# Third and fourth layer on four batches side by side, mixed weights sent through DRAM

## The chip, the cores and the metric

The kernel runs on one core of a Trainium2 chip. The metric is the device time of one execution, in microseconds; a version is measured in several runs and its median is compared. All arithmetic is in fp32.

## The reference

`x` is 32 batches of 32 tokens with 128 features, `cond_8` gives each batch 8 numbers. Four residual layers follow one another:

```python
x = x + L0(x)   # x @ W_base.T + b, and 8 LoRA terms of rank 16, weighted by cond_8[b], times 2
x = x + L1(x)   # each batch: its 2 best of 8 experts (by cond_8), gelu(x @ gate) * (x @ up) @ down, width 512,
                # weighted by a softmax of the two; and one shared expert of the same form for all
x = x + L2(x)   # w[b] = sum over g of cond_8[b, g] * weight[g] * mask;  x[b] @ w[b].T + bias
x = x + L3(x)   # the best expert of 8 by cond_8[b]: silu(x @ up.T + bu) * (x @ gate.T + bg) @ down.T + bd, width 256
```

In L2 each batch has a 128x128 matrix of its own, a mixture of the same eight group weights. In L3 each batch picks one expert, with weights of 3 x 256 x 128 numbers and three biases.

## The kernel before, in words

The engines run lists written by hand (`block.sync`, `gpsimd`, `scalar`, `vector`, `tensor`), tied by semaphores; nothing plans the order. Features lie on the 128 partitions, the 1024 tokens on columns, batch by batch (32 columns each). All DMAs are issued by SP (lines 259 to 282).

**Front (to 37 us).** The inputs arrive in the order lead, constants, small, `l2w`, shared, eight experts. L0 is two halves of 512 tokens. DVE takes the two best experts of each batch and builds tables from them (lines 513 to 603): the batches are packed by expert into tiles of four batches (`GB`), 22 tiles for L1 (`N1`) and 14 for L3 (`N3`), and `tab_off`, `tab_e` hold each slot's column and each tile's expert. Meanwhile PE computes seven of the eight chunks of the shared expert (lines 801 to 811, products of 512 columns). `wpick` and `wrow` (lines 649, 650) give the weight of each slot and stand on DVE ahead of the first product of L1.

**Expert layer L1 (37 to 93 us).** For each tile POOL gathers four batches into `xg` (L311), DVE copies the expert's gate weights (`copy_gate`, L615) and ACT its up and down weights (L378) into `wt`, PE computes gate, up and down (L832, L838, L847, four products of 128 columns each), ACT the gelu (L391), DVE the product (`mult`, L622) and the weighted sum into `x2` (`add_blocks`, L637). Two tiles (`u` = 0, 1) alternate in 11 steps. The copies wait on `ex_there`, which SP raises as experts arrive.

**Third layer L2 (94.7 to 109 us).** For the first six batches (`QB`) the mixed matrix `wsum` is computed during the front: DVE masks the weights (`mw`, L541), ACT scales them (`terms`, L358), POOL adds them (L298, L301), PE uses them on L887. For the other 26, DVE scales the tokens instead (`xs`, L689), and PE adds up eight products per part (L897). One chunk of the shared expert is computed in between (L875, L876, L891). DVE writes `x3` (L697).

**Fourth layer L3 (109 to 127 us) and end.** The batches are gathered again into 14 tiles (`xg3`), each with its expert's weights in `l3w`, which SP loads by a table (L276) as soon as the tables stand. Per tile PE does `up_gate3` (L913, eight products) and `down3` (L922), ACT the silu (L446), DVE the product (L724) and the sum (L733); ACT spreads the result to its columns in `x4` (L454). One output DMA of 512 KB ends the kernel (L282).

Semaphore counts stand for the order: `past(engine, semaphore, n)` is a wait that is left out where `n` is 0. PE's loop of L3 in full:

```python
pe.wait_ge(in_l3, 16 * N3)
up_gate3(0)
for t in range(1, N3):
    up_gate3(t)
    down3(t - 1)
down3(N3 - 1)
```

Of the kernel before, what the change touches and what calls it, by code (L numbers as in the profile page):

```python
# [16 lines left out]
B, S, D, E, R = 32, 32, 128, 8, 16  # L17
# [4 lines left out]
GB = 4  # L22
# [3 lines left out]
N3 = (B + E * (GB - 1)) // GB  # L26
S1, S3 = N1 * GB, N3 * GB
# [4 lines left out]
BU3, BG3, BD3 = range(3 * I3, 3 * I3 + 2 * C3 + 1, C3)  # L32
W3 = BD3 + 1
ROW1 = 2 * GB + 4
LEVELS = E.bit_length() - 2
NK = B // GB


PARTS = (0, 6, 16, 28, B)
NQ, QB = len(PARTS) - 1, PARTS[1]  # L40
QT = S * max(hi - lo for lo, hi in zip(PARTS, PARTS[1:]))
NXS = 6
LATE = 2 * C1 - 1

# [17 lines left out]
SM, NSM = columns([("cond_er", B), ("cond_bc", E * B), ("b_base", 1), ("b_mix", 1)])  # L62
# [24 lines left out]
def build(nc, lead_d, cst_d, small_d, shared_d, l2w_d, expert_d, l3w_d, out_d):  # L87
# [7 lines left out]
    with ctx:  # L95
# [16 lines left out]
        l2w = sb("l2w_sb", [P, (E + 1) * P])  # L112
        exw = sb("expert_sb", [P, E, W1])
        l3w = sb("l3w_sb", [P, N3, W3])
# [10 lines left out]
        x3 = sb("x3", [P, NB * S])  # L125
        x4 = sb("x4", [P, NB * S])
# [5 lines left out]
        xg3 = sb("xg3", [P, N3, TT])  # L132
        ysum = [sb(f"ysum{u}", [P, TT]) for u in range(3)]
        mw = sb("mw", [P, E, P])
        terms = [sb(f"terms{n}", [P, E, P]) for n in range(2)]
        wsum = sb("wsum", [P, QB, P])
        xs = [sb(f"xs{n}", [P, QT]) for n in range(NXS)]
        zeros = sb("zeros", [P, HT // 2])

# [6 lines left out]
        sel = sb("sel", [B, 2, E])  # L146
# [12 lines left out]
        cnt = sb("cnt", [B, 2 * E])  # L159
        ctmp = sb("ctmp", [B, 2 * E, NK])  # L160
        nt = sb("nt", [B, 2, E])
        cumt = sb("cumt", [B, 2, E, E])
        cum = sb("cum", [B, 2, E])
        st = sb("st", [B, 2, E])
        st4 = sb("st4", [B, 2, E])
        pos = sb("pos", [B, 2, E])
        eq = sb("eq", [B, S1 + S3, E])
        mt = sb("mt", [B, S1 + S3])
        mb = sb("mb", [B, S1 + S3])
        offf = sb("offf", [1, S1 + S3])  # L170
        le = sb("le", [1, N1 + N3, E])
        ef = sb("ef", [1, N1 + N3])
        ec = sb("ec", [1, N1 + N3])
        tab_off = sb("tab_off", [1, S1 + S3], i32)
        tab_e = sb("tab_e", [1, N1 + N3], i32)
# [803 lines left out]
```

## Time and profile before

| | us |
|---|---|
| median of 3 runs | 137.99 (135.85, 137.99, 138.09) |
| the profiled execution's own time | 135.68 |
| its span, first to last instruction | 133.7 |
| TensorE busy | 123.5 |
| VectorE busy | 93.6 |
| ScalarE busy | 77.7 |
| GpSimd busy | 40.3 |

The span is what the trace covers; the execution's own time has 2.0 us more around it. PE is TensorE's products, PEld its weight loads, DVE VectorE, ACT ScalarE, POOL GpSimd. A busy share is an average over stages; the windows by stage and the chain of waits tell which engine sets the pace where.

### The profile page before, as it was taken

The numbers are of one execution on the slowest core, as the hardware profiler recorded it, in microseconds if no ns is written. First come the engines' busy times: TensorE is split into PE (matmuls) and PEld (weight loads), VectorE is DVE, ScalarE is ACT, GpSimd is POOL, SyncE is SP. The second block draws the span as 40 slices with busy tenths as digits, with TensorE's granted clock in tenths as the row PEclk, the third lists the DMA queues.
The fourth block names the chain that finished last, engine by engine and source line by source line (L and its number), as shares of the span: only waits on it lengthen the run. The fifth ranks groups of instructions, "written<-read, shape, count | busy, mean of one in ns | idle before, by whom it ended". The sixth has DMA issues, their size and how long they took to land.

```text
span 133.7 us, 3288 instructions
## 1 busy us (share of the span) xinstructions
PE 123.5 (92%) x830; PEld 100.8 (75%) x830; DVE 93.6 (70%) x277; ACT 77.7 (58%) x208; POOL 40.3 (30%) x161
## 2 busy tenths in 40 slices
PE   6899999999699999999999999999999979999940
PEld 5343434336599999999999999998676669999930
DVE  1675999979967676767575767675799647485860
ACT  3509988786636666676666676751600025687760
POOL 4003799349903211321132113200000037730000
PEclk9999999999999999999999999999999999999995
DMA  4999999129999910000000000000000000000003
GB/s 115 318 397 423 423 428 421 46 64 287 318 306 326 316 58 2 0 0 5 2 0 0 7 2 0 0 0 5 2 0 0 0 0 7 0 2 0 0 2 159
DMA packets 4098, 14.86 MB, mean 111 GB/s; under 512 B 464, under 2 KB 624, under 8 KB 4080
## 3 DMA queue, kind: packets, MB, share of 16 engines
q1 hardware_dynamic: 4080, 14.66, 29.9%
q8 instruction: 6, 0.10, 0.3%
q14 instruction: 12, 0.10, 0.3%
HBM read 14.13 MB, written 0.52 MB: 110 GB/s over the span
## 4 chain that ended last, share of the span: by engine, by line
PE 78%; DVE 10%; DMA 3%; issue 2%; DVEq 1%; ACT 1%; SPq 1%; ACTq 0%
PE py L847 15%; PE pu L838 13%; PE pg L832 13%; PE py L897 5%; PE pg L913 5%; PE pu L913 4%; PE py L922 4%; PE pm L897 3%; DMA lead_sb<-lead_dram 3%; PE pg L801 3%; PE pu L804 3%; PE py L811 2%; DVE wt L615 2%; DVE hb L554 2%; PE py L792 1%
## 5 line engine op out<-in xcount | busy, mean ns | idle before, releaser
L378 ACT COPY wt<-expert_sb 128x512 f32 x44 | 26.9, 617 | 16.5 <-PE pu L838 9.0
L311 POOL COPY xg<-x 128x32 f32 x88 | 14.5, 212 | 41.5 <-PE pu L838 37.7
L847 PE MATMUL py<-hb,wt 128*128 128x128 f32 x176 | 23.4, 276 | 0.4 <-DVE hb L622 0.4
L832 PE MATMUL pg<-xg,wt 128*128 128x128 f32 x176 | 23.3, 275 | 0.2 <-DVE wt L615 0.2
L838 PE MATMUL pu<-xg,wt 128*128 128x128 f32 x176 | 23.3, 275 | 0.0
L622 DVE TENSOR_TENSOR hb<-pu,gl 128x512 f32<-128x512 f32 x22 | 15.1, 691 | 10.2 <-PE pu L838 9.8
L832 PEld LDWEIGHTS pg<-xg,wt 128*128 128x128 f32 x176 | 21.4, 192 | 1.0 <-issue 1.0
L847 PEld LDWEIGHTS py<-hb,wt 128*128 128x128 f32 x176 | 21.4, 192 | 0.7 <-DVE hb L622 0.6
L637 DVE SCALAR_TENSOR_TENSOR x<-py,wslot,x 128x32 f32 x88 | 16.1, 244 | 8.1 <-PE py L847 8.0
L838 PEld LDWEIGHTS pu<-xg,wt 128*128 128x128 f32 x176 | 21.4, 192 | 0.0
L358 ACT ACTIVATE terms<-mw,small_sb 128x128 f32<-128x128 f32 x48 | 14.9, 390 | 4.0 <-DVE mw L541 3.4
L298 POOL TENSOR_TENSOR terms<-terms 128x512 f32<-128x512 f32 (+1 forms) x12 | 12.5, 1040 | 11.3 <-ACT terms L358 10.9
L391 ACT ACTIVATE gl<-pg 128x512 f32<-128x512 f32 x22 | 13.1, 598 | 4.3 <-PE pg L832 3.9
L334 POOL COPY xg<-x 128x32 f32 x48 | 7.7, 213 | 24.7 <-DVE x L697 22.5
L615 DVE COPY wt<-expert_sb 128x512 f32 x22 | 11.6, 531 | 0.4 <-issue 0.4
L724 DVE SCALAR_TENSOR_TENSOR hb<-pu,l3w_sb,gl 128x128 f32<-128x128 f32 x28 | 8.5, 347 | 4.1 <-PE pu L913 2.3
L446 ACT ACTIVATE gl<-pg,l3w_sb 128x128 f32<-128x128 f32 x28 | 8.7, 363 | 4.0 <-PE pg L913 3.8
L689 DVE TENSOR_TENSOR xs<-x,small_sb 128x320 f32<-128x320 f32 (+2 forms) x24 | 9.2, 441 | 1.2 <-PE py L897 1.1
L913 PE MATMUL pg<-xg,l3w_sb 128*128 128x128 f32 x56 | 8.6, 276 | 1.0 <-DVE xg L747 1.0
L922 PE MATMUL py<-hb,l3w_sb 128*128 128x128 f32 x56 | 8.8, 279 | 0.2 <-DVE hb L724 0.2
L913 PE MATMUL pu<-xg,l3w_sb 128*128 128x128 f32 x56 | 8.5, 275 | 0.0
L454 ACT COPY x<-ysum 128x32 f32 x48 | 6.8, 218 | 2.6 <-issue 2.5
(111 smaller groups left out, 145.3 us busy)
## 6 DMA issues: line engine op xcount, KB each, us to landing
expert_sb<-expert_dram SPq DMA_DIRECT2D x8, 768.0 KB, 12.9
l3w_sb<-l3w_dram SPq DMA_DIRECT2D x14, 386.5 KB, 4.1
shared_sb<-shared_dram SPq DMA_DIRECT2D x1, 768.0 KB, 7.3
l2w_sb<-l2w_dram SPq DMA_DIRECT2D x1, 576.0 KB, 5.8
out_dram<-x SPq DMA_DIRECT2D x1, 512.0 KB, 3.0
lead_sb<-lead_dram SPq DMA_DIRECT2D x1, 384.0 KB, 4.2
lead_sb<-lead_dram SPq DMA_DIRECT2D x1, 320.0 KB, 3.2
small_sb<-small_dram SPq DMA_DIRECT2D x1, 145.0 KB, 4.7
```

The source lines that it names most:

```text
L311: nc.gpsimd.tensor_copy(xg[u][:, j * S:(j + 1) * S], x1[:, ds(offs[u * GB + j], S)]).then_inc(xg_ready[u], 1)
L358: nc.scalar.activation(terms[b % 2][:, g, :], mw[:, g, :], ACT.Copy, scale=sm("cond_bc")[:, g * B + b:g * B + b + 1]).then_inc(terms_ready, 1)
L378: return nc.scalar.copy(wt[u][:, lo:lo + I1], exw[:, ds(e, 1), lo:lo + I1].rearrange("p o n -> p (o n)"))
L391: nc.scalar.activation(gl[u][:], pg[u][:], ACT.Gelu_apprx_tanh).then_inc(gelu_done[u], 1)
L615: V.tensor_copy(wt[u][:, 0:I1], exw[:, ds(e, 1), 0:I1].rearrange("p o n -> p (o n)")).then_inc(wg_ready[u], 1)
L622: V.tensor_tensor(hb[u][:], pu[u][:], gl[u][:], ALU.mult).then_inc(h_ready[u], 1)
L637: V.scalar_tensor_tensor(x2[:, ds(offs[j], S)], py[u][:, j * S:(j + 1) * S], wslot[:, s:s + 1], x2[:, ds(offs[j], S)], ALU.mult, ALU.add). ...
L832: last = mm(pg[u][:, c * TT:(c + 1) * TT], wt[u][:, c * P:(c + 1) * P], xg[u][:], start=True, stop=True)
L838: last = mm(pu[u][:, c * TT:(c + 1) * TT], wt[u][:, I1 + c * P:I1 + (c + 1) * P], xg[u][:], start=True, stop=True)
L847: last = mm(py[u][:, 0:TT], wt[u][:, 2 * I1 + c * P:2 * I1 + (c + 1) * P], hb[u][:, c * TT:(c + 1) * TT], start=(c == 0), stop=(c == C1 - 1))
L913: last = mm(result[:, c * TT:(c + 1) * TT], l3w[:, t, lo + c * P:lo + (c + 1) * P], xg3[:, t, :], start=True, stop=True)
L922: last = mm(py[u][:, 0:TT], l3w[:, t, 2 * I3 + c * P:2 * I3 + (c + 1) * P], hb[u][:, c * TT:(c + 1) * TT], start=(c == 0), stop=(c == C3 - 1))
```

## The change

L3 gathers no longer. Both last layers run over eight groups of four neighbouring batches (`NG`). In each group the four batches stand side by side on the output's partitions: batch `j` of a group gives rows `32 j` to `32 j + 31`, so a product has 32 output rows, and the weights are the moving side (512 columns for up and gate, 128 for down and for L2). The layers' values are turned between layouts on PE (`turn`, `turn_hidden`) against an identity.

L2's mixing becomes matrix products: the group weights lie on 128 partitions as (token group of 32, group g, four), masked by POOL, and `mix(n)`, put after four steps of L1's loop, runs eight products each of 32 rows against 32 columns by 512. DVE copies the result to `planes`, adding 1 on the diagonal (the residual), SP writes the planes to DRAM (`mix_dram`) and reads them back turned into `wmix`, one matrix per batch. `mw`, `terms`, `wsum`, `xs` go, and so do POOL's, ACT's and DVE's work for them.

L3's weights are loaded once per batch, 32 loads of 384 KB, in four parts of eight batches: the first early, the next after the mix into the same memory, the third and fourth over the experts of L1 when they have had their last use. The biases are loaded broadcast to 32 partitions, 32 loads of 80 KB. The expert of a batch comes from `tab_3`, and L3's half of the tables goes. `wpick` and `wrow` move up between the shared products. The masked weights' loads stand between experts 1 and 2, `l2w` no longer ahead of the shared weights. The output is written in eight parts of 64 KB, each when it is ready.

```diff
-        l3w = sb("l3w_sb", [P, N3, W3])
+        wide = sb("wide_sb", [P, 2 * P + 512 + 2 * GB])
...
+        arena = sb("arena", [P, B // 2 * W3])
+        early = B // 4 * W3
+        lm, mask = arena[:, early:early + QW], arena[:, early + QW:early + 2 * QW]
+        planes = arena[:, early + 2 * QW:]
+        late_w3 = exw[:].rearrange("p e n -> p (e n)")
+        wmix = sb("wmix", [P, B, P])
+        b3 = sb("b3", [P, NG, WB3])
+        def w3(b, lo, n):
+            home, at = (arena, b) if b < B // 2 else (late_w3, b - B // 2)
+            return home[:, at * W3 + lo:at * W3 + lo + n]
...
+        x3n, x3t = xg, hs
+        ug = [wt[u][:, 0:2 * I3] for u in range(2)]
+        sl = [wt[u][:, 2 * I3:3 * I3] for u in range(2)]
+        h3 = [wt[u][:, 3 * I3:4 * I3] for u in range(2)]
+        ht = [wt[u][:, 4 * I3:5 * I3] for u in range(2)]
...
-            sp.dma_start(l2w[:], l2w_d).then_inc(in_l2, 16)
             sp.dma_start(shw[:], shared_d).then_inc(in_sh, 16)
-            for e in range(E):
+            for e in range(2):
                 sp.dma_start(exw[:, e, :], expert_d[e]).then_inc(in_ex[e], 16)
-
-            for e in range(E):
-                sp.wait_ge(in_ex[e], 16)
+            sp.dma_start(lm, l2w_d).then_inc(in_l2, 16)
+            sp.dma_start(mask, mask_d).then_inc(in_l2, 16)
+            for e in range(2, E):
+                sp.dma_start(exw[:, e, :], expert_d[e]).then_inc(in_ex[e], 16)
+            sp.dma_start(wide[:], wide_d).then_inc(in_wide, 16)
...
+            def load_biases(part, e):
+                for n in range(B // 4):
+                    b = part * (B // 4) + n
+                    sp.dma_start(b3[b % GB * S:(b % GB + 1) * S, b // GB, :],
+                                 l3b_d[ds(e[n], 1)].rearrange("o p n -> p (o n)")).then_inc(in_b3, 16)
...
+            def load_weights(part, e):
+                for n in range(B // 4):
+                    b = part * (B // 4) + n
+                    sp.dma_start(w3(b, 0, W3), l3w_d[ds(e[n], 1)].rearrange("o p n -> p (o n)")
+                                 ).then_inc(in_w3[b // GB], 16)
...
+            def write_planes(pair_of_r):
+                sp.wait_ge(plane_ready, 4 * (pair_of_r + 1))
+                for r in range(2 * pair_of_r, 2 * pair_of_r + 2):
+                    for j in range(GB):
+                        t = r * S + j * TS
+                        sp.dma_start(mix_d[:, t:t + TS, :].rearrange("b t o -> b (t o)"),
+                                     planes[j * B:(j + 1) * B, r * QW:(r + 1) * QW]).then_inc(mix_out, 16)
+            def read_planes(pair_of_r):
+                sp.wait_ge(mix_out, 16 * 2 * GB * (pair_of_r + 1))
+                for r in range(2 * pair_of_r, 2 * pair_of_r + 2):
+                    rows = slice(r * S, (r + 1) * S)
+                    sp.dma_start(wmix[rows, :, :], mix_d[:, rows, :].rearrange("b t o -> t b o")).then_inc(in_mix, 16)
...
+            sp.wait_ge(tab3_ready, 1)
+            e = experts3(0)
+            load_weights(0, e)
+            for n in range(E):
+                sp.wait_ge(in_ex[n], 16)
                 sp.sem_inc(ex_there, 1)
...
-            for u in range(2):
-                sp.wait_ge(y3_spread[u], GB * LAST3)
-            sp.wait_ge(y3_added, 2 * GB)
-            sp.dma_start(out_d, x4[:, 0:T]).then_inc(out_sent, 16)
-            sp.wait_ge(out_sent, 16)
+            load_biases(0, e)
+            write_planes(0)
+            e = experts3(1)
+            load_biases(1, e)
+            read_planes(0)
+            write_planes(1)
+            e = experts3(2)
+            load_biases(2, e)
+            read_planes(1)
+            sp.wait_ge(mix_done, 2 * GB)
+            e = experts3(1)
+            load_weights(1, e)
+            e = experts3(3)
+            load_biases(3, e)
+            for part in range(2, 4):
+                e = experts3(part)
+                if part == 3:
+                    for u in range(2):
+                        sp.wait_ge(wg_ready[u], N1 // 2)
+                        sp.wait_ge(wu_ready[u], N1 // 2)
+                        sp.wait_ge(wd_ready[u], N1 // 2)
+                else:
+                    for u in range(2):
+                        tiles = (LAST_USE[GB - 1] - u) // 2 + 1
+                        sp.wait_ge(wg_ready[u], tiles)
+                        sp.wait_ge(wu_ready[u], tiles)
+                        sp.wait_ge(wd_ready[u], tiles)
+                load_weights(part, e)
+            for q in range(NG):
+                sp.wait_ge(x4_ready, q + 1)
+                sp.dma_start(out_d[q * P:(q + 1) * P, :], b3[:, q, 2 * I3:]).then_inc(out_sent, 16)
+            sp.wait_ge(out_sent, 16 * NG)
...
+            pool.wait_ge(in_l2, 16 * 2)
+            for c in range(2):
+                cols = slice(c * 512, (c + 1) * 512)
+                nc.gpsimd.tensor_tensor(lm[:, cols], lm[:, cols], mask[:, cols], ALU.mult).then_inc(masked, 1)
...
+            pool.wait_ge(in_b3, 16 * B)
+            for q in range(NG):
+                pool.wait_ge(x3n_ready, q + 1)
+                nc.gpsimd.tensor_tensor(b3[:, q, 2 * I3:], x3n[q % 2][:], b3[:, q, 2 * I3:], ALU.add).then_inc(x3b_ready, 1)
...
+            def turn(q):
+                act.wait_ge(x3t_done, q + 1)
+                nc.scalar.copy(x3t[:, q * P:(q + 1) * P], pm[q % 2][:, P:2 * P]).then_inc(x3t_ready, 1)
+            def silu(q):
+                act.wait_ge(ug_ready, q + 1)
+                past(act, h3_ready, max(q - 1, 0))
+                nc.scalar.activation(sl[q % 2], ug[q % 2][:, 0:I3], ACT.Silu).then_inc(silu_ready, 1)
+            def turn_hidden(q):
+                act.wait_ge(ht_done, q + 1)
+                past(act, y3_done, max(q - 1, 0))
+                nc.scalar.copy(ht[q % 2], pu[q % 2][:, 0:I3]).then_inc(ht_ready, 1)
+            turn(0)
+            for q in range(NG):
+                if q + 1 < NG:
+                    turn(q + 1)
+                if q:
+                    turn_hidden(q - 1)
+                silu(q)
+            turn_hidden(NG - 1)
...
+            V.tensor_copy(tab_3[:], pm[0][0:1, FIRST:FIRST + B]).then_inc(tab3_ready, 1)
...
+            link(V.tensor_tensor(wpick[:], eq[:], wd[:].unsqueeze(1).broadcast_to([B, S1, E]), ALU.mult))
             shared_mult(3)
-
...
+            V.tensor_reduce(wrow[:], wpick[:], AX, ALU.add).then_inc(wrow_ready, 1)
...
-            link(V.tensor_tensor(wpick[:], eq[:, 0:S1, :], wd[:].unsqueeze(1).broadcast_to([B, S1, E]), ALU.mult))
-            V.tensor_reduce(wrow[:], wpick[:], AX, ALU.add).then_inc(wrow_ready, 1)
...
+                if MIX <= i < MIX + GB:
+                    n = i - MIX
+                    dve.wait_ge(in_wide, 16)
+                    dve.wait_ge(mix_done, 2 * n + 2)
+                    for rr in range(2):
+                        r, half = n // 2 * 2 + rr, n % 2
+                        V.scalar_tensor_tensor(planes[:, r * QW + half * 512:r * QW + (half + 1) * 512], diag,
+                                               diag_at[:, 2 * r + half:2 * r + half + 1], pm[rr][:],
+                                               ALU.is_equal, ALU.add).then_inc(plane_ready, 1)
...
+            def keep_x3(q):
+                dve.wait_ge(x3_done, q + 1)
+                if q >= 2:
+                    dve.wait_ge(x3t_done, q - 1)
+                    dve.wait_ge(x3b_ready, q - 1)
+                V.tensor_tensor(x3n[q % 2][:], pm[q % 2][:, 0:P], b_mix, ALU.add).then_inc(x3n_ready, 1)
+            def add_bias3(q):
+                dve.wait_ge(ug_done, q + 1)
+                past(dve, h3_ready, max(q - 1, 0))
+                V.tensor_tensor(ug[q % 2], pg[q % 2][:], b3[:, q, 0:2 * I3], ALU.add).then_inc(ug_ready, 1)
+            def mult3(q):
+                dve.wait_ge(silu_ready, q + 1)
+                past(dve, ht_done, max(q - 1, 0))
+                V.tensor_tensor(h3[q % 2], sl[q % 2], ug[q % 2][:, I3:], ALU.mult).then_inc(h3_ready, 1)
+            def finish3(q):
+                dve.wait_ge(y3_done, q + 1)
+                dve.wait_ge(x3b_ready, q + 1)
+                V.tensor_tensor(b3[:, q, 2 * I3:], py[q % 2][:, 0:P], b3[:, q, 2 * I3:], ALU.add).then_inc(x4_ready, 1)
+            dve.wait_ge(in_wide, 16)
+            keep_x3(0)
             dve.wait_ge(sh_gelu, LATE + 1)
             dve.wait_ge(sh_u, LATE + 1)
-            dve.wait_ge(y_done[0], N1 // 2)
             V.tensor_tensor(hb[0][:], pu[0][:], gl[0][:], ALU.mult).then_inc(sh_h, 1)
...
+            keep_x3(1)
+            dve.wait_ge(sh_d, LATE + 1)
+            V.tensor_tensor(x2[:, HT:T], pg[1][:], x2[:, HT:T], ALU.add).then_inc(x2_ready, 1)
+            dve.wait_ge(in_b3, 16 * B)
+            for q in range(NG):
+                add_bias3(q)
+                if q + 2 < NG:
+                    keep_x3(q + 2)
+                if q >= 2:
+                    finish3(q - 2)
+                mult3(q)
+            finish3(NG - 2)
+            finish3(NG - 1)
...
+            mm(pm[0][0:B, RANK:RANK + E], k("tri"), sel[:], start=True, stop=True)
+            mm(pm[0][0:B, COUNT:COUNT + E], ones[:, 0:B], sel[:], start=True, stop=True)
+            mm(pm[0][0:1, FIRST:FIRST + B], topf[:, 0:1], k("eye"), start=True, stop=True).then_inc(rank_done, 1)
...
+            def slot_weights():
+                pe.wait_ge(wrow_ready, 1)
+                mm(pm[1][:, 0:S1], ones[:], wrow[:], start=True, stop=True).then_inc(wslot_done, 1)
+            def mix(n):
+                if n == 0:
+                    pe.wait_ge(in_small, 16)
+                    pe.wait_ge(masked, 2)
+                    pe.wait_ge(tabs_ready, TABLES)
+                    pe.wait_ge(wslot_ready, 1)
+                else:
+                    pe.wait_ge(plane_ready, 2 * n)
+                for j in range(GB):
+                    for rr in range(2):
+                        r, half = n // 2 * 2 + rr, n % 2
+                        rows = slice(r * S, (r + 1) * S)
+                        last = mm(pm[rr][j * B:(j + 1) * B, :], sm("cond_mix")[rows, j * B:(j + 1) * B],
+                                  lm[rows, half * 512:(half + 1) * 512], start=True, stop=True)
+                        if j == GB - 1:
+                            last.then_inc(mix_done, 1)
+            for i in range(LAST1):
+                gate_up(1, i)
+                if i == 0:
+                    slot_weights()
+                down(0, i)
+                gate_up(0, i + 1)
+                down(1, i)
+                if MIX <= i < MIX + GB:
+                    mix(i - MIX)
...
+            def project2(q):
+                if q >= 2:
+                    pe.wait_ge(x3t_ready, q - 1)
+                for j in range(GB):
+                    b = q * GB + j
+                    last = mm(pm[q % 2][j * S:(j + 1) * S, 0:P], x2[:, b * S:(b + 1) * S], wmix[:, b, :],
+                              start=True, stop=True)
+                last.then_inc(x3_done, 1)
+            def turn(q):
+                pe.wait_ge(x3n_ready, q + 1)
+                nc.tensor.transpose(pm[q % 2][:, P:2 * P], x3n[q % 2][:], eye).then_inc(x3t_done, 1)
+            def up_gate3(q):
+                pe.wait_ge(in_w3[q], 16 * GB)
+                pe.wait_ge(x3t_ready, q + 1)
+                past(pe, ug_ready, max(q - 1, 0))
+                for j in range(GB):
+                    b = q * GB + j
+                    last = mm(pg[q % 2][j * S:(j + 1) * S, :], x3t[:, b * S:(b + 1) * S], w3(b, 0, 2 * I3),
+                              start=True, stop=True)
+                last.then_inc(ug_done, 1)
+            def turn_hidden(q):
+                pe.wait_ge(h3_ready, q + 1)
+                past(pe, ht_ready, max(q - 1, 0))
+                for c in range(C3):
+                    last = nc.tensor.transpose(pu[q % 2][:, c * P:(c + 1) * P], h3[q % 2][:, c * P:(c + 1) * P], eye)
+                last.then_inc(ht_done, 1)
+            def down3(q):
+                pe.wait_ge(ht_ready, q + 1)
+                past(pe, x4_ready, max(q - 1, 0))
+                for c in range(C3):
+                    for j in range(GB):
+                        b = q * GB + j
+                        last = mm(py[q % 2][j * S:(j + 1) * S, 0:P], ht[q % 2][:, c * P + j * S:c * P + (j + 1) * S],
+                                  w3(b, 2 * I3 + c * P, P), start=(c == 0), stop=(c == C3 - 1))
+                last.then_inc(y3_done, 1)
+            pe.wait_ge(in_wide, 16)
+            pe.wait_ge(in_mix, 16 * GB)
+            pe.wait_ge(plane_ready, 2 * GB)
             for u in range(2):
                 pe.wait_ge(y_added[u], GB * (N1 // 2))
...
+            project2(0)
+            project2(1)
+            turn(0)
...
-            pe.wait_ge(in_l3, 16 * N3)
-            up_gate3(0)
-            for t in range(1, N3):
-                up_gate3(t)
-                down3(t - 1)
-            down3(N3 - 1)
+            pe.wait_ge(sh_gelu, LATE + 1)
+            for q in range(NG):
+                up_gate3(q)
+                if q + 1 < NG:
+                    if q == 0:
+                        pe.wait_ge(x2_ready, 3)
+                    turn(q + 1)
+                if q + 2 < NG:
+                    project2(q + 2)
+                if q >= 2:
+                    down3(q - 2)
+                if q >= 1:
+                    turn_hidden(q - 1)
+            down3(NG - 2)
+            turn_hidden(NG - 1)
+            down3(NG - 1)
```

## Rows read from the trace of the kernel before

**Rows 1.** The page: an engine's busy time and instructions; rate of the transfers in 40 slices.
```profile
PE 123.5 (92%) x830; PEld 100.8 (75%) x830; DVE 93.6 (70%) x277; ACT 77.7 (58%) x208; POOL 40.3 (30%) x161
...
GB/s 115 318 397 423 423 428 421 46 64 287 318 306 326 316 58 2 0 0 5 2 0 0 7 2 0 0 0 5 2 0 0 0 0 7 0 2 0 0 2 159
```

**Rows 2.** Windows: length, PE, PEld, DVE, ACT, POOL busy, clock, DMA share, GB/s.
```profile
11.00:29.20 18.20, 17.62 (x41) 7.28 (x42) 15.32 (x37) 15.92 (x50) 11.71 (x18) 1.00 0.73 299
29.20:37.10 7.90, 6.12 (x38) 4.24 (x36) 7.63 (x9) 5.25 (x11) 7.25 (x18) 1.00 0.90 289
37.10:92.97 55.87, 55.86 (x497) 55.73 (x498) 37.68 (x125) 35.43 (x58) 11.97 (x72) 1.00 0.18 60
...
94.69:109.10 14.41, 13.45 (x62) 9.39 (x61) 12.46 (x34) 1.73 (x6) 0.21 (x2) 1.00 0.00 0
109.10:127.20 18.10, 18.07 (x159) 17.90 (x160) 11.75 (x40) 12.25 (x65) 7.49 (x47) 1.00 0.01 2
127.20:133.70 6.50, 1.51 (x12) 1.16 (x10) 2.07 (x11) 2.23 (x14) 0.00 (x0) 0.77 0.21 83
```

**Rows 3.** Chain of waits in order of time: start, us, what.
```profile
8.93 0.06 PE pm L787 x2
...
24.01 0.33 PE pm L822 x2
24.34 1.06 PE pg L801 x2
25.40 0.86 PE pu L804 x2
...
33.92 1.34 DVE wpick L649
...
37.11 1.16 PE py L847 x8
38.27 0.89 PE pg L832 x8
...
95.95 0.94 PE pg L891 x2
```

**Rows 4.** Costliest groups: line, engine, operation, count, busy us, mean ns, idle before.
```profile
L847 PE MATMUL py<-hb,wt 128*128 128x128 f32 x176 | 23.4, 276 | 0.4 <-DVE hb L622 0.4
...
L622 DVE TENSOR_TENSOR hb<-pu,gl 128x512 f32<-128x512 f32 x22 | 15.1, 691 | 10.2 <-PE pu L838 9.8 <-issue 0.2
...
L298 POOL TENSOR_TENSOR terms<-terms 128x512 f32<-128x512 f32 (+1 forms) x12 | 12.5, 1040 | 11.3 <-ACT terms L358 10.9
...
L446 ACT ACTIVATE gl<-pg,l3w_sb 128x128 f32<-128x128 f32 x28 | 8.7, 363 | 4.0 <-PE pg L913 3.8
L724 DVE SCALAR_TENSOR_TENSOR hb<-pu,l3w_sb,gl 128x128 f32<-128x128 f32 x28 | 8.5, 347 | 4.1 <-PE pu L913 2.3 <-ACT gl L446 1.4
...
L733 DVE SCALAR_TENSOR_TENSOR ysum<-py,l3w_sb,xg 128x128 f32<-128x128 f32 x12 | 4.2, 348 | 2.8 <-ACT x L454 2.2
L301 POOL TENSOR_TENSOR wsum<-terms 128x128 f32<-128x128 f32 x6 | 4.1, 690 | 0.5
```

**Rows 5.** Line L615, DVE's gate copies: ns minimum, median, maximum; first and last start.
```profile
L615 DVE COPY wt<-expert_sb x22: 426/427/1412, 29.8 to 87.5; 128x512 f32 x22
```

**Rows 6.** DMA: packets, then issues by line with KB each, us to landing.
```profile
DMA packets 4098, 14.86 MB, mean 111 GB/s; under 512 B 464, under 2 KB 624, under 8 KB 4080
...
expert_sb<-expert_dram SPq DMA_DIRECT2D x8, 768.0 KB, 12.9
l3w_sb<-l3w_dram SPq DMA_DIRECT2D x14, 386.5 KB, 4.1
...
out_dram<-x SPq DMA_DIRECT2D x1, 512.0 KB, 3.0
...
cst_sb<-cst_dram SPq DMA_DIRECT2D x1, 54.8 KB, 2.9
```

**Rows 7.** Timeline of SP's DMA issues, the last one: start, us, line.
```profile
130.40 0.35 SPq L282 DMA_DIRECT2D out_dram<-x  x1
```

More of the change, by code:

```diff
@@ L31 @@
 W1 = 3 * I1
-BU3, BG3, BD3 = range(3 * I3, 3 * I3 + 2 * C3 + 1, C3)
-W3 = BD3 + 1
+W3 = 3 * I3
+WB3 = 2 * I3 + P
 ROW1 = 2 * GB + 4
-LEVELS = E.bit_length() - 2
 NK = B // GB
[L39 to L42, printed above, removed]
+NG = B // GB
+TS = S // GB
+QW = TS * D
 LATE = 2 * C1 - 1
+MIX = 1
 WARM = 3
@@ L429, in _ @@
             nc.scalar.activation(idle[:, 1:2], ones[:, 0:1], ACT.Silu)
-            offs = load(act, regs[0:2 * GB], slots(N1 // 2), TOKEN)
-            act.wait_ge(x3_ready, NQ)
-            act.wait_ge(pads_set, 3)
-            for u in range(2):
-                for j in range(GB // 2, GB):
-                    nc.scalar.copy(xg3[:, u, j * S:(j + 1) * S], x3[:, ds(offs[u * GB + j], S)]
-                                   ).then_inc(xg3_second, 1)
-            def silu(u, i):
-                act.wait_ge(up3_done[u], i + 1)
-                for c in range(C3):
-                    past(act, h3_ready[c][u], i)
-                    cols = slice(c * TT, (c + 1) * TT)
-                    nc.scalar.activation(gl[u][:, cols], pg[u][:, cols], ACT.Silu,
-                                         bias=l3w[:, ds(i * 2 + u, 1), BU3 + c:BU3 + c + 1].rearrange("p o n -> p (o n)")
-                                         ).then_inc(silu_done[c][u], 1)
@@ L518, in _ @@
             link(V.tensor_scalar(second[:], k("iota_e"), topf[:, 1:2], None, ALU.is_equal))
[L519 to L520 removed]
+            V.tensor_tensor(sel[:], first[:], second[:], ALU.add).then_inc(sel_ready, 1)
             dve.wait_ge(exp_done, 1)
@@ L536, in _ @@
                                        ALU.mult, ALU.mult).then_inc(hs_ready, 1)
-            dve.wait_ge(in_l2, 16)
-            for h in range(2):
-                some = slice(h * E // 2, (h + 1) * E // 2)
-                V.tensor_tensor(mw[:, some, :], l2w[:, 0:E * P].rearrange("p (g o) -> p g o", g=E)[:, some, :],
-                                l2w[:, E * P:].unsqueeze(1).broadcast_to([P, E // 2, P]), ALU.mult).then_inc(mw_ready, 1)
             for h in range(2):
@@ L711, in _ @@
-            offs = load(dve, regs[0:2 * GB], slots(N1 // 2), TOKEN)
-            finish_part(NQ - 1)
-            def bias3(u, i, at):
-                return l3w[:, ds(i * 2 + u, 1), at:at + 1].rearrange("p o n -> p (o n)")
-            def mult3(u, i):
-                past(dve, y3_done[u], i)
-                dve.wait_ge(gate3_done[u], i + 1)
-                for c in range(C3):
-                    dve.wait_ge(silu_done[c][u], i + 1)
-                    cols = slice(c * TT, (c + 1) * TT)
-                    V.scalar_tensor_tensor(hb[u][:, cols], pu[u][:, cols], bias3(u, i, BG3 + c), gl[u][:, cols],
-                                           ALU.add, ALU.mult).then_inc(h3_ready[c][u], 1)
@@ L860, in _ @@
             pe.wait_ge(x2_ready, 2)
-            gate_up(1, 0)
-            pe.wait_ge(wrow_ready, 1)
-            mm(pm[1][:, 0:S1], ones[:], wrow[:], start=True, stop=True).then_inc(wslot_done, 1)
-            down(0, 0)
-            gate_up(0, 1)
-            down(1, 0)
-            for i in range(1, LAST1):
-                step(i)
+            def slot_weights():
[26 more added lines that the diff above has]
+                    mix(i - MIX)
             gate_up(1, LAST1)
```

356 lines of the change are left out of this document (84 added, 272 removed).

## The prediction

> **What bounds the kernel now.** I read the busy shares first [rows 1]: TensorE is busy for 92% of the span, the next engine for 70%. The windows by stage [rows 2] say where: from 37.10 to 92.97 us (the expert layer) PE is busy 55.86 of 55.87 us, from 109.10 to 127.20 (fourth layer) 18.07 of 18.10, from 94.69 to 109.10 (third layer) 13.45 of 14.41. The granted clock is 1.00 in all three, the 2.4 GHz level. The chain of waits [rows 3] agrees: in the expert layer it is one PE group of 8 records and 0.89 us behind the other. Only from 29.20 to 37.10 is PE idle for long (6.12 busy of 7.90); there the chain runs through VectorE, `wpick` (1.34 us) among it. So the sum is one of PE time, plus the openings in which PE waits.
>
> One thing decides the rest. A product in fp32 is two records: 88 products on L847 are 176 [rows 4], the second on the same columns of the array. The step from record to record is 0.43 us at 512 columns (L804, 0.86 for two) and 0.11 at 128 (0.89 for eight) [rows 3].
>
> **Front: -2.6 us.** Removed: `mw` and 48 `terms` on ACT, 18 adds on POOL, half of the rank tables, and from the path `wpick` and `wrow`, which now lie beside PE's shared products. DVE's copies from L615 take 0.43 us, but up to 1.41 while POOL adds [rows 5]; POOL's added multiplies (two, some 1.0 us each) end before. PE idle from 11.00 to 37.10 is 0.58 + 1.78 = 2.36 us [rows 2]. The shared weights no longer queue behind the third layer's, which gives 0.4 more; a cast for `tab_3` takes back 0.15. I take 2.6 (between 1.5 and 2.8). SP now issues eight weight loads ahead of its `ex_there` signals: at 0.4 to 0.6 us each after about 14 us they end near 19, and the first waiter comes at 29. The two loads of 0.5 MB put ahead of expert 2 delay experts by some 2.5 us at the rate of the early stage; an expert took 12.9 us to land [rows 6], and expert 2 is needed after 40 us.
>
> **Expert layer: unchanged, 55.87 us, but for the mix.** `mix` adds 4 times 8 products of 512 columns to PE, which is the bound, so nothing hides them. Nothing in the trace has two products side by side, so I bound: at the top one after the other, 16 records x 0.43 = 6.9 us; at the bottom only what two records on one tile take, plus what it costs to start the others. The nearest row for that start is L787, 0.06 us for two small records [rows 3]: 2 x 0.43 + 7 x 0.06 = 1.28. To this comes a change of tile shape: L822, a product with one output row, takes 0.33 instead of 144/512 of 0.86, which is 0.24, and L801 behind it 1.06 instead of 0.86; together 0.29 us for going away and back. I take the bottom, 1.57 a mix, since the eight products share neither rows and columns of the array nor a bank slice: **+6.3 us** (top 4 x 7.2 = 28.7). The copies to `planes` are 2 x 0.69 us on DVE (price of L622); DVE has 37.68 of 55.87 us busy, so per pair of tiles 3.6 of 5.4 us, and it fits. Behind the wait for `mix_done` stands `mult(1, i + 1)`, which PE wants only after 1.78 us of gate and up products: no stall.
>
> **Third and fourth layer: -32.5 us, +24.7 us.** 14.41 + 18.10 us of windows go [rows 2]. In their place stand eight iterations. PE in one: `up_gate3` 2 x 0.43 + 3 x 0.06 = 1.04; `project2` 2 x 0.11 + 0.18 = 0.40; `down3` 4 x 0.11 + 0.18 = 0.62; three turns of 128 columns, between one record and two each, 0.11 to 0.22, say 0.50 in all; two excursions between tile shapes, 0.58. Sum 3.14, times 8 = 25.1 us. One after the other `up_gate3` is 3.44, `project2` 0.89 and `down3` 1.78, so the upper bound of an iteration is 7.2.
> Beside it, per iteration: DVE adds the bias at 128x512 (0.69), keeps x3 (0.35), finishes (0.35) and multiplies 256 columns (between 0.35 and 0.69, say 0.45), 1.85 us; ACT 0.36 + 0.45 + 0.45 = 1.3; POOL one add of 0.45 to 0.69 [rows 4]. All below 3.14. ACT holds `silu(q)` behind `turn_hidden(q - 1)`, DVE holds `add_bias3(q + 1)` behind `mult3(q)`; that loop (turn, copy, silu, product, hand-overs) is about 2.0 us, also below.
> The opening: after `project2(0)` come DVE, a turn and an ACT copy behind the Silu table, with the shared product of L891 (0.94 [rows 3]) in the gap: 1.6 us. The end: behind the last `up_gate3` stand add, silu, product, turn, copy, `down3`, finish with hand-overs, 3.9 us, against 3.2 now from 127.20 to the output's issue at 130.40 [rows 7]; of the 25.1 about 2.7 lie in it (two `down3`, two turns, their excursions). The last output is 64 KB; a load of 54.8 KB took 2.9 us to land, the 512 KB output 3.0 [rows 6]: nothing gained. So 25.1 - 2.7 + 0.7 + 1.6 = 24.7.
>
> **The transfers** grow from 14.9 [rows 6] to some 29 MB: 32 weight loads of 384 KB for 14, 32 bias loads, 2 MB out to DRAM and back. I cost them at nothing. From 37.10 to 92.97 the queues run at 18% [rows 2]; at 420 GB/s, the early rate [rows 1], the added 14 MB are 35 us. The last planes are complete near 67 us and wanted near 98. The tightest is the last quarter of the weights, which waits on SP for the last `wd_ready`, near 94: eight issues and 3.1 MB, 8 us, wanted by `up_gate3(6)` near 120, with 18 us to spare. If that cover failed, each us late would be one us of the end.
>
> **The sum:** 133.7 - 2.6 + 6.3 - 32.5 + 24.7 = 129.6 us of span. The profiled execution took 135.68 for 133.7, so 131.6. That stands against 135.68, and the runs shown have a median of 137.99 (135.85 to 138.09). Forecast 132.
>
> **A rule against the trace.** The trace shows fp32 as two records per product, in order. The Trainium skill, "TensorE: Matmul & The Clock Gate", section "Part 3: Packing small matmuls — row/col tiling", says that products on different tiles overlap (2.38 times for three tiles side by side, 10.6 for sixteen) and also that matmuls start and end strictly in program order. The first half is the bottom end above, the second half is the rival B; no row here shows either.
>
> **Rivals.**
> A, the forecast: 0.53. Its own range is 127 (turns of one record, excursions half as dear) to 138 (iterations of 3.9 us, a front gain of 1.5).
> B, only neighbours overlap: 0.20, **slower**. If records start in order, the second of product 1 waits for its first, and product 2 starts no earlier than that second: four products take 5 steps, not 8 and not 2. `up_gate3` is then 2.15, `project2` 0.56, `down3` 9 x 0.11 = 1.0, together 1.65 more per iteration, 13.2 us; a mix is 9 x 0.43 = 3.9, 10.4 us more for four. That gives 155. For: in the trace of before no record ever leaves its order. Against: nothing else ties the quarters. It decides early: 4.1 us of it take the forecast to 135.7, 9.2 of its 23.6 put the kernel 2% behind the median.
> C, no overlap at all, the change does not do what it says: 0.09. 4.05 x 8 + 5.6 x 4 = 55 more, 187 us. Against: the products differ in place; for: no row with overlap.
> L, hand-overs bind: 0.09. An iteration of 4.2 us by DVE and ACT in order instead of 3.1 gives 140, no change. Now the fourth layer hides such loops (18.07 of 18.10 busy), but its products are twice as many.
> D, the clock falls to the 1.2 GHz level in the last stage: 0.05. The granted clock is 1.00 up to 127.20 and 0.77 in the last 6.5 us, where PE is busy for 1.51 [rows 2]. It would add up to the 24.7 us once more: 156.
> E, a transfer is late (read back in runs of 512 bytes, or SP's order): 0.04, 134 to 142.
>
> **Numbers.** The range is to hold 8 in 10: 125 to 160 takes in A's range, L, most of B, half of D and most of E (0.51 + 0.09 + 0.15 + 0.03 + 0.03 = 0.81) and leaves out C. Since both signs hold much, A's own 127 to 138 is the one to look at if side by side works. A change of under 2% is about what a measurement of this kernel cannot tell from none. Faster by over 2%: 0.46 of A, 0.02 of E, 0.01 of L = 0.49. Within: 0.06 of A, 0.07 of L, 0.01 of E = 0.14. Slower: 0.01 of A, B, C, D, 0.02 of the rest = 0.37.
>
> **What would show it.** `up_gate3`'s group of 8 records: 1.0 us (A), 2.15 (B), 3.4 (C). A mix: 1.6, 4.2 or 7.2 us between two expert groups. An iteration: 3.1 us, with PE the busiest engine; if PE idles on ACT or DVE there, it is L. First expert `down` near 34.6 instead of 37.11. PE's wait for `in_mix` and `in_w3`: none. PEclk 1.00 up to the last turn. The forecast is wrong if the groups' length is, since the mixes and the iterations rest on it.

## The result, and the profile after

The changed kernel takes 123.77 us (median of 10 runs, 122.97 to 126.17) against 137.29 for the kernel before: a ratio of 0.909, interval 0.904 to 0.913. Some executions of every kernel fall in a slower state, mostly one to two per cent longer; a ratio here compares the executions in the faster state alone, so it is not the quotient of the two medians. The forecast was 132, with a range of 125 to 160; its own case A had 127 to 138. The direction was right, the gain more than twice what was forecast, and the time lies below the range. The profiled execution took 123.53 us for a span of 121.7.

The page of the changed kernel, busy times, PE's clock and its transfers:

```profile
PE 116.1 (95%) x948; PEld 82.4 (68%) x948; DVE 78.5 (64%) x230; ACT 56.5 (46%) x104; POOL 22.0 (18%) x104
...
PEclk9999999999999999999999999999999999999999
...
DMA packets 14450, 29.53 MB, mean 243 GB/s; under 512 B 1728, under 2 KB 7008, under 8 KB 14432
```

PE is still the bound, even more so (92% in [rows 1]); the transfers have doubled from [rows 6]. The windows of the changed kernel, with the columns of [rows 2]: front, expert layer with the mixes, opening of the last layers, their first groups, steady groups, and the end.

```profile
11.00:30.05 19.05, 18.93 (x46) 8.15 (x47) 14.74 (x38) 5.84 (x10) 3.74 (x10) 1.00 1.02 419
...
34.01:94.65 60.64, 60.64 (x561) 56.67 (x562) 42.81 (x133) 35.64 (x59) 12.59 (x75) 1.00 0.67 171
...
96.37:98.93 2.56, 2.03 (x23) 0.81 (x27) 1.08 (x3) 1.46 (x3) 0.91 (x2) 1.00 1.04 414
98.93:102.68 3.75, 3.66 (x40) 1.13 (x44) 3.02 (x6) 0.95 (x3) 0.46 (x1) 1.00 1.02 410
102.68:112.35 9.67, 9.67 (x145) 4.37 (x148) 6.06 (x16) 3.82 (x12) 2.18 (x5) 1.00 0.77 299
...
115.54:121.70 6.16, 2.53 (x53) 1.32 (x44) 1.99 (x6) 1.06 (x3) 0.00 (x0) 1.00 0.14 40
```

Four steady groups take 9.67 us with PE busy throughout. The chain of waits of the changed kernel (start, us, what) shows the first `down`, a mix, one steady group and the end:

```profile
33.63 0.38 PE pm L796 x2
34.01 1.09 PE py L785 x8
...
43.13 1.02 PE pm L811 x16
44.15 1.09 PE pg L770 x8
...
105.10 0.99 PE pg L856 x8
106.09 0.26 PE pm L848
106.35 0.36 PE pm L842 x8
106.71 0.44 PE py L873 x16
107.14 0.37 PE pu L864 x2
107.51 1.00 PE pg L856 x8
...
119.20 0.29 DVE b L683
```

A group is `up_gate3` 0.99, turn 0.26, `project2` 0.36, `down3` 0.44, two turns 0.37: 2.41 us from 105.10 to 107.51. Where the 12.0 us of span went, stage by stage:

| | forecast | measured |
|---|---|---|
| front, first `down` at 37.11 before [rows 3] | -2.6 | -3.1 (34.01) |
| four mixes | +6.3 | +4.9 (4 x (1.02 + 0.20)) |
| last two layers up to the last DVE result | -7.8 | -12.5 |
| output transfer | 0 | -1.2 |
| sum | -4.1 | -11.9 |

For the third row: from 94.69 to 130.30 before are 35.6 us; from 96.37, where both shared products are over, to 119.49 now are 23.1. For the fourth: from there to the end of the span, 3.4 us before and 2.2 now.

### The profile page after: what moved, and what is told of

It is laid out like the page before. It is cut to its first block, busy times and chain, and to the rows that moved or that the text cites. A ratio compares the mean times of both kernels' runs of the same rounds, so it can differ in the third digit from the quotient of the medians.

```text
span 121.7 us, 3306 instructions
## 1 busy us (share of the span) xinstructions
PE 116.1 (95%) x948; PEld 82.4 (68%) x948; DVE 78.5 (64%) x230; ACT 56.5 (46%) x104; POOL 22.0 (18%) x104
## 4 chain that ended last, share of the span: by engine, by line
PE 94%; DVE 1%; issue 1%; ACT 1%; DVEq 0%; ACTq 0%
PE pg L770 17%; PE py L785 16%; PE pu L776 16%; PE pg L856 7%; PE pg L739 5%; PE py L749 5%; PE pu L742 5%; PE pm L811 3%; PE py L873 3%; PE pu L864 3%; PE pu L713 2%; PE pg L717 2%; PE pm L842 2%; PE py L730 2%; PE pm L848 1%; PE py L719 1%
## 5 line engine op out<-in xcount | busy, mean ns | idle before, releaser
L374 POOL COPY xg<-x 128x32 f32 x88 | 14.7, 212 | 56.6 <-PE pu L776 46.9
L770 PEld LDWEIGHTS pg<-xg,wt 128*128 128x128 f32 x176 | 21.5, 192 | 3.8 <-issue 3.8
L770 PE MATMUL pg<-xg,wt 128*128 128x128 f32 x176 | 23.6, 277 | 0.0
L604 DVE TENSOR_TENSOR hb<-pu,gl 128x512 f32<-128x512 f32 x22 | 15.2, 692 | 10.5 <-PE pu L776 6.8
L425 ACT ACTIVATE gl<-pg 128x512 f32<-128x512 f32 x22 | 13.1, 597 | 10.6 <-PE pg L770 9.2
L405 ACT ACTIVATE gl<-pg 128x512 f32<-128x512 f32 x7 | 4.2, 597 | 17.1 <-PE pg L739 17.1
L597 DVE COPY wt<-expert_sb 128x512 f32 x22 | 9.3, 426 | 1.1 <-issue 0.7
L739 PE MATMUL pg<-x,shared_sb 128*128 128x512 f32 x14 | 7.3, 605 | 0.1
L390 POOL TENSOR_TENSOR b<-xg,b 128x128 f32<-128x128 f32 x8 | 3.6, 455 | 20.7 <-DVE xg L668 20.7
L749 PE MATMUL py<-hb,shared_sb 128*128 128x512 f32 x14 | 7.2, 598 | 0.1
L742 PE MATMUL pu<-x,shared_sb 128*128 128x512 f32 x14 | 7.1, 592 | 0.0
L678 DVE TENSOR_TENSOR wt<-wt 128x256 f32<-128x256 f32 x8 | 3.5, 439 | 5.5 <-ACT wt L474 5.5
L540 DVE TENSOR_TENSOR hb<-pu,gl 128x512 f32<-128x512 f32 x7 | 4.8, 692 | 3.3 <-PE pu L742 2.2
L673 DVE TENSOR_TENSOR wt<-pg,b 128x512 f32<-128x512 f32 x8 | 5.5, 686 | 0.4 <-PE pg L856 0.4
L657 DVE SCALAR_TENSOR_TENSOR arena<-wide_sb,pm 128x512 f32<-128x512 f32 x8 | 5.6, 744 | 0.0
```

The lines of the kernel that those rows point to most:

```text
L374: nc.gpsimd.tensor_copy(xg[u][:, j * S:(j + 1) * S], x1[:, ds(offs[u * GB + j], S)]).then_inc(xg_ready[u], 1)
L425: nc.scalar.activation(gl[u][:], pg[u][:], ACT.Gelu_apprx_tanh).then_inc(gelu_done[u], 1)
L597: V.tensor_copy(wt[u][:, 0:I1], exw[:, ds(e, 1), 0:I1].rearrange("p o n -> p (o n)")).then_inc(wg_ready[u], 1)
L604: V.tensor_tensor(hb[u][:], pu[u][:], gl[u][:], ALU.mult).then_inc(h_ready[u], 1)
L739: mm(pg[n % 2][:], shw[:, c * P:(c + 1) * P], x1[:, half], start=True, stop=True).then_inc(sh_g, 1)
L742: mm(pu[n % 2][:], shw[:, I1 + c * P:I1 + (c + 1) * P], x1[:, half], start=True, stop=True).then_inc(sh_u, 1)
```

## The experiments

**S**, my theory after the result: products on different quarters of the array's columns overlap wholly, and starting one costs next to nothing; a turn is one record where a product is two; a change of tile shape and back costs about 0.28 us. The rivals stand with each run.

**Side by side, or short by itself?** All four products of a group on one quarter:

```diff
-last = mm(pg[q % 2][j * S:(j + 1) * S, :], x3t[...], w3(b, 0, 2 * I3), start=True, stop=True)
+last = mm(pg[q % 2][0:S, :], x3t[...], w3(b, 0, 2 * I3), start=True, stop=True)
```

> The four up and gate products of a group all write output rows 0 to 31, so they sit on the same quarter of the array; rows 32 to 127 keep old values. Theory S (products on different quarters overlap wholly, those on one quarter follow one another): a group of 8 records takes 8 x 0.43 = 3.44 us instead of 0.99, about 2.5 us more in each of 8 iterations, 20 us in all, near 143 to 144 us. Theory N (a product with 32 output rows is short by itself, wherever it stands): the group stays near 1.0 us and the time at 123.8.

144.31 us, one run; the kernel leaves out output rows 32 to 127 of up and gate. The chain of waits of this kernel:

```profile
103.56 3.59 PE pg L856 x8
107.16 0.26 PE pm L848
107.42 0.36 PE pm L842 x8
```

The same eight records take 3.59 us instead of 0.99 and the turn and `project2` behind them stay: 2.6 us in each of eight groups, the 20.5 us by which the time grew. What makes the four products short is their place on the output partitions; on one quarter they cost what C said. Theory N falls.

**What does a start cost?** `up_gate3`'s products cut into two of 256 columns, all four quarters for one half, then for the other:

```diff
-for j in range(GB): mm(pg[...][j * S:(j + 1) * S, :], ..., w3(b, 0, 2 * I3))
+for half in range(2):
+    for j in range(GB): mm(pg[...][j * S:(j + 1) * S, cols], ..., w3(b, half * I3, I3))
```

> Each up and gate product of 512 columns is cut into two of 256, first all four quarters for the first half, then all four for the second; the same columns stream in all. Theory S (starting a neighbour costs about 0.007 us, as the records of the changed kernel show): 8 products instead of 4 cost at most 0.1 us more per group, under 1 us in all, 124 to 125. Theory R (the prediction's price of 0.06 us per product started): 4 x 0.06 = 0.24 us more per group, 1.9 us in all, near 125.7.

123.88 us, ratio 0.908 (0.900 to 0.916). In the chain of this kernel the group, now 16 records, stays at 1.00 us:

```profile
105.90 1.00 PE pg L858 x16
```

Four more starts cost 0.01 us, not 0.24: the prediction's 0.06 us per start is refuted. In the changed kernel itself, windows of PE's records on L856 (length, PE busy with the records at work in it, PEld, clock, DMA share, GB/s) give the size:

```profile
98.85:98.89 0.04, 0.03 (x4) 0.03 (x5) 1.00 1.32 538
98.89:99.30 0.41, 0.41 (x4) 0.13 (x8) 1.00 1.03 405
99.30:99.34 0.04, 0.04 (x8) 0.00 (x0) 1.00 1.16 461
```

Four records start within 0.04 us, none for 0.41, then the other four: the first records of all four products, then all second ones, under 0.01 us apart.

**Must neighbours stand behind each other in the list?** The same halves, but both of one quarter in a row:

```diff
-for half in range(2):
-    for j in range(GB): ...
+for j in range(GB):
+    for half in range(2): ...
```

> As the kernel with products cut in two, but both halves of a quarter directly behind each other, then the next quarter. Theory Q (each quarter takes its own work as it comes, order does not matter): as that kernel, 124 to 125. Theory O (a product that waits for its quarter holds all behind it): the second half of each quarter waits 0.43 us for the first, and only then the next quarter starts; a group takes 5 x 0.43 = 2.15 us instead of 0.86, 1.2 us more in each of 8 iterations, near 133 to 134.

123.37 us, ratio 0.906 (0.899 to 0.912): as before it. The chain shows 1.02 us for the group:

```profile
105.01 1.02 PE pg L858 x16
106.03 0.26 PE pm L848
```

Theory O falls, and with it rival B's mechanism: a product whose quarter is busy does not hold the products for other quarters behind it. The run also settles what the first experiment left open, where the four products shared their output columns as well as the quarter: here the two halves of a quarter write different columns, and if these ran side by side, a group would stream for 0.43 us and not take 1.02.

**Is a turn half a product?** The three turns as fp32 products with the identity:

```diff
-nc.tensor.transpose(pm[q % 2][:, P:2 * P], x3n[q % 2][:], eye)
+mm(pm[q % 2][:, P:2 * P], x3n[q % 2][:], eye, start=True, stop=True)
```

(and the same for the two of `turn_hidden`)

> The three turns of an iteration are ordinary fp32 products with the identity instead of transposes. Theory S (a turn is one record of 0.11 us where a product is two): 3 x 0.11 us more per iteration, 8 iterations, about 2.5 us, near 126.3. Rival (a turn's 0.26 us is latency and change of tile shape, and its streaming is hidden): under 0.5 us more.

126.73 us, ratio 0.930 (0.923 to 0.937). The chain of this kernel:

```profile
104.56 0.42 PE pm L848 x2
...
105.77 0.64 PE pu L864 x4
```

Two records for one, 0.42 for 0.26 and 0.64 for 0.37: 0.43 us more per group, 3.0 us in all. A turn streams in one record.

**One change of shape less per group.** The turn of x3 goes behind `turn_hidden`, two groups ahead (and `turn(1)` ahead of the loop):

```diff
-turn(q + 1); project2(q + 2); down3(q - 2); turn_hidden(q - 1)
+project2(q + 2); down3(q - 2); turn_hidden(q - 1); turn(q + 2)
```

> The turn of x3 moves from between up_gate3 and project2 to directly behind turn_hidden, two groups ahead, so that an iteration leaves the side-by-side shape once instead of twice; the same products are computed. Theory S (going to the full shape and back costs 0.28 us beyond streaming: turn 0.26 for 0.11, project2 0.35 for 0.22): about 0.28 us less in each of 7 iterations, 1.9 us in all, near 121.8. Rival (the extra time of turn and project2 is the latency of their own inputs, not of the shape): no change, 123.8.

123.86 us, ratio 0.910 (0.902 to 0.918): no gain. The chain of this kernel tells two things:

```profile
104.39 1.00 PE pg L857 x8
105.39 0.22 PE pm L843 x8
105.60 0.44 PE py L874 x16
106.04 0.37 PE pu L865 x2
106.41 0.31 PE pm L849
```

`project2` fell from 0.36 to 0.22, as forecast, but the turn is now 0.31 and not 0.11: it waits for DVE, which keeps x3 only behind the 0.69 us of the bias add. The first two groups lost more the same way. The shape was paid in one place and an order in another.

**The same with the order put right,** against the kernel just shown: DVE keeps x3 ahead of the bias add, ACT does the silu ahead of its two copies:

```diff
-add_bias3(q); keep_x3(q + 2)              # DVE
+keep_x3(q + 2); add_bias3(q)
-turn_hidden(q - 1); turn(q + 2); silu(q)  # ACT
+silu(q); turn_hidden(q - 1); turn(q + 2)
```

> One excursion per iteration as before this, and the order changed so that the turn finds its input: DVE keeps x3 ahead of the bias add, ACT does the silu ahead of both copies, also in the first and last group. In the kernel with one excursion the turn took 0.31 us, of which 0.2 waited for DVE, and the first two groups lost 1.7 us. Theory S (what is left is order, the shape costs 0.28): an iteration takes 1.0 + 0.22 + 0.44 + 0.37 + 0.11 = 2.15 instead of 2.41, 1.5 us less, and the end 0.3 less; 122 if the first groups lose nothing, 123 if they lose one. Rival (DVE's order, now with the wait for project2 ahead of the bias add, binds): 124 or more.

122.45 us (6 runs), ratio 0.897 (0.891 to 0.903), against 123.57 (6 runs) for the changed kernel on the same chip; the slowest of the six, 122.94, lies below the fastest of the other six, 123.17. The chain of this kernel:

```profile
105.38 0.99 PE pg L857 x8
106.37 0.22 PE pm L843 x8
106.59 0.44 PE py L874 x16
107.03 0.37 PE pu L865 x2
107.39 0.11 PE pm L849
107.50 1.00 PE pg L857 x8
```

A group takes 2.12 us, 0.29 less than 2.41: the price of one excursion. This is the fastest kernel of the study, 1.1 us ahead of the changed one.

**The output in one piece:**

```diff
-for q in range(NG): sp.wait_ge(x4_ready, q + 1); sp.dma_start(out_d[q * P:(q + 1) * P, :], ...)
+sp.wait_ge(x4_ready, NG); sp.dma_start(<all of out_d>, <all of b3's last columns>)
```

> The changed kernel with one output transfer of 512 KB behind the last group instead of eight of 64 KB. Theory S (the last piece lands about 1.1 us sooner because it is small and seven of eight are already out): 1.0 to 1.3 us slower, near 124.9. The prediction's step (a small transfer takes as long as the large one): no change, 123.8.

124.87 us, ratio 0.919 (0.912 to 0.925), 1.1 us over the changed kernel's 123.77, 1.3 over its 123.57 on the same chip (the last run of this section). A step that the prediction held at zero was worth that.

**What gained the front?** `wpick` and `wrow` moved up in the kernel before, and moved back in the changed one:

```diff
 # kernel before                          # changed kernel: the reverse
+link(V.tensor_tensor(wpick[:], ...))     # to here, ahead of shared_mult(3), wrow behind it
-link(V.tensor_tensor(wpick[:], ...))     # from behind copy_gate(0, 1, e[2]), with wrow
```

> The kernel before, with wpick and wrow alone moved up between the shared products, as in the change. The prediction's front: they stood on the path with 1.34 + 0.88 us, so 2.2 us less than before, a ratio of 0.984. Rival (they only wait in the place of something else, as the other table work, the adds on GpSimd and the terms still slow VectorE there): under 1 us less, a ratio over 0.993.

135.51 us (10 runs) against 135.77, ratio 0.998 (0.994 to 1.001): nothing clear of noise, at most 0.8 us.

> The changed kernel with wpick and wrow back behind the gate copies. In the kernel before, moving them alone gained 0.3 us, since VectorE was the bound of the shared stage. Theory P (the move pays only together with the lighter VectorE work, and then in full): 2.0 to 2.3 us slower than the changed kernel, near 126. Rival (their place never mattered, the front's gain is the lighter table work alone): under 0.6 us slower.

124.06 us, ratio 0.908 (0.899 to 0.916): 0.3 to 0.5 us over the changed kernel, whichever of its two medians is taken, and the two kernels' runs overlap (123.36 to 124.38 here). So the move gives little in either kernel, and without it the changed kernel keeps nearly the whole gain of the front. The windows of the first of these two, front in two parts, and its first `down`:

```profile
11.00:29.20 18.20, 16.53 (x38) 6.51 (x38) 15.94 (x39) 15.47 (x48) 11.70 (x12) 1.00 0.73 304
29.20:37.10 7.90, 7.60 (x42) 4.97 (x40) 6.29 (x9) 5.54 (x12) 6.28 (x14) 1.00 0.70 208
```

```profile
37.29 1.09 PE py L847 x8
```

PE now loses its time in the first part (16.53 us busy of 18.20, against 17.62 in [rows 2]): DVE was nearly full there (15.32 us of 18.20 in [rows 2], 15.94 now), and the work moved in pushed the rest back: the first `down` starts at 37.29 for 37.11. In the changed kernel the gate copies no longer slow down, as its rows on L597 show (columns of [rows 5]):

```profile
L597 DVE COPY wt<-expert_sb x22: 416/427/428, 28.7 to 89.2; 128x512 f32 x22
```

The maximum is 428 ns where [rows 5] had 1412. With `wpick` back at its old place in this kernel it takes 0.87 us for 1.34, and it starts so early that PE's gate and up products mostly cover it:

```profile
34.47 1.16 PE py L785 x8
```

The first `down` starts at 34.47: 2.6 of the 3.1 us remain without the move, 0.5 go with it.

**Is the mix on PE's path?** Its eight products issued twice:

```diff
-for j in range(GB):
+for again, j in [(again, j) for again in range(2) for j in range(GB)]:
```

> Each of the four mixes issues its eight products twice. Theory S (PE is the bound there, and sixteen products on eight tiles take four records in a row): 0.88 us more in each of 4, 3.5 us, near 127.3. Prediction's start price of 0.06 us per product: 0.86 + 0.48 = 1.34 each, 5.4 us, near 129. Rival (the mix lies beside other engines' waits): under 1 us.

Four runs, two at 126.52 and 126.77 us, two at 129.07 and 129.48. The profiled one took 126.52, 3.0 us over the changed kernel's profiled 123.53; the upper two are left aside. The chain of this kernel:

```profile
42.95 1.88 PE pm L811 x32
44.82 1.09 PE pg L770 x8
```

1.88 for 1.02: 0.86 us more, two records of 0.43, for eight more products, with nothing left over for their starts. The prediction's price would have made it 1.34 us more.

**How much cover do the transfers have?** The mixes 27 us later:

```diff
-MIX = 1
+MIX = 6
```

> The changed kernel with the four mixes behind the seventh to tenth step of the expert layer instead of the second to fifth, so that the way through DRAM and the weight loads queued behind it on SP start some 27 us later. Theory S (they are hidden because they start early, and once late each us counts in full): the planes come back near 107 instead of before 96, then the weights of the last groups, some 9.4 MB issued behind them, bind at about 400 GB/s until near 130; 134 to 140 in all, with PE waiting in the last stage. Rival (enough cover is left): under 126.

144.88 and 148.04 us, 21 and 24 us over the changed kernel's 123.57, beyond the 134 to 140 that I expected. The chain of the longer run, its windows, and PE's longest waits:

```profile
111.96 10.76 DMA b<-l3b_dram
...
125.41 1.87 PE pg L856 x8
```

```profile
98.00:102.00 4.00, 0.00 (x0) 0.00 (x0) 0.00 (x0) 0.06 (x1) 0.00 (x0) 0.66 0.80 242
102.00:106.00 4.00, 0.00 (x0) 0.00 (x0) 0.00 (x0) 0.00 (x0) 0.00 (x0) 0.50 0.99 198
...
126.00:130.00 4.00, 4.00 (x39) 1.67 (x35) 1.70 (x4) 0.62 (x3) 0.45 (x1) 0.50 1.03 415
```

```profile
PE pm L842 <- issue: 12.6, 1, 12.6
PE pm L848 <- DVE xg L668: 7.8, 1, 7.8
```

PE idles twice: 12.6 us ahead of the first `project2` (L842), for the planes, and 7.8 us in the second group, where DVE's bias add waits for the last bias loads, which SP issues behind weights. Its granted clock falls to 0.50, the 1.2 GHz level, while it idles, and a group's products at that level take 1.87 us. So the cover is real, it is needed, and when it goes rival D comes along with rival E. The two waits are 20.4 of the 24.5 us by which this span (146.2) is longer than the changed kernel's; the other 4 us are about what the work at 0.50 costs (the 4.00 us of PE work in the last window would take 2.0 at 1.00), an estimate and not a measured split.

**The changed kernel once more,** as the measure beside the order put right, the mix issued twice and `wpick` moved back, on the same chip:

> The changed kernel once more, on the chip of the last three, as their measure: 123.5 to 124.2 on every theory.

123.57 us, ratio 0.905 (0.899 to 0.911).

## Why the prediction was wrong, step by step

**Bound and mechanism: right.** PE sets the pace before and after, all the rest lies beside it: in the steady groups PE is busy for 9.67 of 9.67 us, and waits for `in_mix` and `in_w3` do not occur. Case A, overlap of all four quarters, is what happened. B, C, L, D and E did not; one quarter for all four products costs what C said per group (3.4 forecast, 3.59 measured), and the order that B rests on does not bind.

**The term that failed: the price of a start, 0.06 us per product, taken from L787 in [rows 3].** That row is the time of two small records on one tile, which follow one another; the neighbour on another tile starts within 0.01 us. It stood at every place of the sum: 9 starts per group (0.54 us), 7 per mix (0.42). Over eight groups and four mixes that is 6.0 us, against 7.9 by which the span was missed: the largest term by far. (With the turns, the output and the front, below, the terms add up to more than 7.9, since some of the starts and turns lie in the opening and the end, whose lengths came out as forecast.) Nor was it a bottom end: I called 1.28 us the lower bound of a mix and built the price of a start into it, so A's own range had no room for the truth. The bottom of an unshown cost was zero.

**The turns**, 0.50 us in all by the middle of one and two records, are one record each: 0.33, another 0.17 us per group, 1.4 in all. Here the bounds were right and the choice between them was not.

**The excursions**, 0.58 us per group from L822 and L801, were right: 2.41 less streams of 0.86, 0.22, 0.44 and 0.33 leaves 0.56, and one removed gave 0.29. For a mix they are 0.36 (0.16 in it, 0.20 in L770 behind), forecast 0.29. Group: 3.14 - 0.54 - 0.17 = 2.43; measured 2.41.

**Opening and end**: from 96.37 to the first `up_gate3` 2.56 us (forecast 1.6 and two `project2` of 0.40, 2.4), from the last `up_gate3` to the last DVE result 3.95 (3.9). Both held.

**The output**, forecast at no gain from a load of 54.8 KB that took 2.9 us: the row of a small load at the kernel's start was no row for a small write behind seven others. It gave 1.1 to 1.3 us.

**The front**: 3.1 for 2.6, and right only in size. The 0.4 us from the earlier shared weights did not come: the first shared product starts at 11.05, against 10.98 before. The 2.2 us of `wpick` and `wrow` are not their own: moved alone they give 0.3, not clear of noise, and moved back they take 0.5 of the 3.1. By elimination the rest came from what else left the front: half of the tables, VectorE's masking, the terms, and POOL's adds, beside which VectorE's copies had taken up to 1.41 us for 0.43. None of these was tried alone, so how the rest splits stays open.

**The Trainium skill's rule.** Of the two halves weighed in the prediction, the overlap holds here, even in fp32: 3.59 against 0.99 us is 3.6 times for four products. The Trainium skill ("TensorE: Matmul & The Clock Gate", Part 3: "Packing small matmuls — row/col tiling") puts about 4 ns between neighbours; the window above has four records within 0.04 us. The prediction called this half its bottom end, but priced a start at 60 ns there. The second half, starts strictly in program order, gave B, and the traces do not agree: in the changed kernel all first records run ahead of the second ones, and with both halves of a quarter in a row the group stays at 1.02 us instead of 2.15. The Trainium skill ("TensorEngine Tiling (Array Packing)", section "Tiling Modes") says that a change of tiling mode drains the engine. The 0.29 us per excursion are in keeping with it; that they are spent on draining no run here shows.

## What to carry to other kernels

Four fp32 products with 32 output rows each, laid on different quarters of the output partitions, cost hardly more than one (0.99 us, where two records of 512 columns are 0.86); then count changes of tile shape (0.29 us for away and back) and put full-shape work together, and check that each piece finds its input there before moving it. When a cost has no row, the lower end is zero, and a row of something that runs one after another is no floor for something that runs side by side. Work that is moved off a path only pays if the place it moves to has room, and a lighter load on the engine may already have covered it.

## What the runs showed of the hardware beyond what I expected

Neighbours' records start by quarter, not by place in the list (1.00 and 1.02 us for both orders). A transposition in fp32 is one record of 0.11 us where a product with the identity is two. The granted clock stayed at 1.00 through the last stage, where 32 of a group's 35 records are products on parts of the array and three are turns, and fell to 0.50 where PE stood idle behind late transfers; it came back to 1.00, fell again in the second wait, and was still at 0.50 from 126 to 130 us, when PE was busy throughout. In the kernel before it was 0.77 over the last 6.5 us, in which PE was busy for 1.51 [rows 2].
